# The VectorE loop of a graph layer, turned by half a pass

**Profile.** How to read it: one execution, slowest core, us unless ns; L and a number is a source line. 1 busy time by engine, 2 the same in 40 slices (tenths; PEclk the granted TensorE clock), 3 DMA queues, 4 the chain that set the end, 5 groups by cost and what they waited for, 6 DMA issues and landing times.

```text
span 2018.0 us, 37246 instructions
## 1 busy us (share of the span) xinstructions
PE 1717.6 (85%) x13479; PEld 1462.7 (72%) x13479; DVE 1274.1 (63%) x2904; ACT 448.0 (22%) x996; POOL 625.2 (31%) x539
## 2 busy tenths in 40 slices
PE   5668998989998999993687888888878877899998
PEld 4457777777776888882566776777767765788887
DVE  8578898898983121123788888888888876312212
ACT  0332223223220010002233222333222333200000
POOL 0024353534432000004455555555555500000000
PEclk9889999999999999996555555555655555899999
DMA  7902221221224444432233333333333330244441
GB/s 123 117 36 90 81 102 71 100 102 70 101 89 179 142 145 155 160 109 69 64 87 84 85 87 87 87 86 84 86 87 87 87 113 1 80 164 176 155 162 44
DMA packets 75841, 203.57 MB, mean 101 GB/s; under 512 B 37259, under 2 KB 51951, under 8 KB 66063
## 3 DMA queue, kind: packets, MB, share of 16 engines
q1 hardware_dynamic: 54671, 141.84, 21.7%
q0 software_dynamic: 20992, 59.37, 11.2%
HBM read 152.90 MB, written 53.57 MB: 102 GB/s over the span
## 4 chain that ended last, share of the span: by engine, by line
PE 73%; DVE 10%; issue 7%; ACT 3%; SPq 3%; another core or an unknown queue 2%; DVEq 1%; DMA 1%; ACTq 0%
PE bank L1223 27%; PE bank L1289 16%; PE bank L1167 10%; PE bank L1272 4%; PE bank L1159 4%; PE bank L1280 3%; PE bank L1345 2%; PE bank L1185 2%; PE bank L1156 2%; DVE big L806 2%; SPq L322 1%; PE bank L1176 1%; PE bank L1231 1%; DVE work L969 1%
## 5 line engine op out<-in xcount | busy, mean ns | idle before, releaser
L463 POOL DMA_INDIRECT ring<-attention_rows,work x420 | 397.2, 946 | 313.8 <-PE bank L1289 156.1
L1289 PE MATMUL bank<-work,ring 128*65 128x48 f32 x3360 | 392.7, 304 | 0.0
L1289 PEld LDWEIGHTS bank<-work,ring 128*65 128x65 f32 x3360 | 384.6, 225 | 8.1
L1223 PE MATMUL bank<-big,ring 128*128 128x256 f32 x1250 | 273.0, 379 | 1.4 <-DVE x_sb L832 1.4
L1223 PE MATMUL bank<-big 128*128 128x256 f32 x1250 | 272.9, 379 | 0.0
L1223 PEld LDWEIGHTS bank<-big,ring 128*128 128x128 f32 x1250 | 236.5, 190 | 33.8 <-DVE x_sb L832 2.2
L1223 PEld LDWEIGHTS bank<-big 128*128 128x128 f32 x1250 | 236.6, 190 | 31.7
L1167 PE MATMUL bank<-big 128*128 128x256 bf16 x1875 | 209.0, 273 | 14.6 <-ACT big L506 14.6
L1167 PEld LDWEIGHTS bank<-big 128*128 128x128 bf16 x1875 | 181.4, 98 | 39.0 <-ACT big L506 18.3
L1280 PE MATMUL bank<-work,ones 96*128 96x192 f32 x168 | 77.7, 562 | 113.7 <-DVE work L969 104.0
L1156 PE MATMUL bank<-work 128*128 128x100 bf16 x800 | 152.8, 210 | 22.0 <-DVE big L806 14.2
(11 more groups left out here) (210 smaller groups left out, 2149.1 us busy)
## 6 DMA issues: line engine op xcount, KB each, us to landing
adjacency<-big SPq DMA_DIRECT2D x25, 1600.0 KB, 5.2
ring<-adjacency SPq DMA_DIRECT2D x25, 1600.0 KB, 6.8
big<-adjacency SPq DMA_DIRECT2D x25, 1600.0 KB, 7.4
ring<-attention_rows,work POOLq DMA_INDIRECT x420
edge_rows<-edge_list SPq DMA_DIRECT2D x1, 4983.0 KB
x_sb<-in_x SPq DMA_DIRECT2D x1, 3072.0 KB
out_x<-xnT SPq DMA_DIRECT2D x24, 128.0 KB, 4.3
attention_rows<-ring SPq DMA_DIRECT2D x13, 135.0 KB, 2.2
```

The lines of the kernel that those rows point to most:

```text
L463: G.indirect_dma_start(out=rows[0:EP, s, c, 0:ZG], out_offset=None, in_=ztab[:, :], in_offset=bass.IndirectOffsetOnAxis(ap=idx[:, g, c:c + ...
L1223: ins = mm(bank[:, 0:D], slots[s][:, b, :], ybuf[:, b, :], start=(b == 0), stop=(b == NT - 1))
L1289: ins = mm(sum_banks[k % 3][0:FH, h * WIN:(h + 1) * WIN], rows[0:EP, s, c, h * FH:(h + 1) * FH], prob[:, k % 2, c, h * WIN:(h + 1) * WIN], ...
```

**Old kernel.**

| what | value |
|---|---|
| time, median of 3 runs | 2023.55 us (2021.65 to 2024.11) |
| the profiled execution | 2019.81 us |
| its span | 2018.0 us |
| PE busy | 1717.6 us (85%) |
| DVE busy | 1274.1 us (63%) |
| ACT busy | 448.0 us (22%) |
| GpSimd (POOL) busy | 625.2 us (31%) |
| PE's share of the chain that ended last | 73% |
| DVE's share of that chain | 10% |

**Reference program.**

```python
h = x @ W0                                   # layer 0
out = segment_sum(h[row] * (dinv[row] * dinv[col])[:, None], col) + b0
x1 = layernorm(x + relu(out))
# layer 1 (its two products with x1 start while layer 0 still runs)
agg = segment_sum(x1[src] * edge_weight[:, None], dst)
x2 = layernorm(x1 + agg @ W_rel.T + b_rel + x1 @ W_root.T)
# layer 2: attention over the edges; layer 3: as layer 0 with edge weights
```

**Modification.** DVE's order of work is turned. Before, the one-hots of both halves of pass i + 1 were built inside pass i, after the first additions, and the sums, the layer norm and the residual of former tiles came after both. Now the loop of pass i begins with the second half's one-hots of pass i itself; then six additions follow, then the first half's one-hots of pass i + 1 with the last two additions among them. So between the first half's and the second half's one-hots of one pass lie `sums0`, `normalise` and `residual`. The second half's one-hots of a pass beyond the last are no longer built, and one load of layer 1 waits for one count less. The semaphore waits of the one-hots on `c_quad` are gone, since the additions' own waits come first.

```diff
                 elif t == 2:
-                    sp.wait_ge(c_oh, nswb * (2 * NT) + 2)
+                    sp.wait_ge(c_oh, nswb * (2 * NT) + 1)
...
-            def free_half(i, h, first=False):
+            def digits_there(i, h):
                 dve.wait_ge(c_dig, i * 2 + (h + 1))
-                if not first:
-                    dve.wait_ge(c_quad, i * QUADS + (QUADS // 2 * (h + 1) - QUADS))
...
-            for h in range(2):
-                free_half(0, h, first=True)
-                one_hot_code(h)
-                one_hot_lo(h)
-                for j in range(3):
-                    weighted(0, h, j)
+            digits_there(0, 0)
+            one_hot_code(0)
+            one_hot_lo(0)
+            for j in range(3):
+                weighted(0, 0, j)
...
                     with dve.Fori(0, nswb) as r:
                         i = nswb * t + r
-                        for q in range(4):
-                            add_weights(t, i, q, r)
-                        free_half(i + 1, 0)
-                        one_hot_code(0)
-                        add_weights(t, i, 4, r)
-                        add_weights(t, i, 5, r)
-                        one_hot_lo(0)
-                        add_weights(t, i, 6, r)
-                        weighted(i + 1, 0, 0)
-                        add_weights(t, i, 7, r)
-                        for j in range(1, 3):
-                            weighted(i + 1, 0, j)
-                        free_half(i + 1, 1)
+                        digits_there(i, 1)
                         one_hot_code(1)
                         one_hot_lo(1)
                         for j in range(3):
-                            weighted(i + 1, 1, j)
+                            weighted(i, 1, j)
+                        for q in range(6):
+                            add_weights(t, i, q, r)
+                        digits_there(i + 1, 0)
+                        one_hot_code(0)
+                        add_weights(t, i, 6, r)
+                        one_hot_lo(0)
+                        add_weights(t, i, 7, r)
+                        for j in range(3):
+                            weighted(i + 1, 0, j)
                 if 1 <= t <= NT:
                     sums0(t - 1)
                     normalise(e0, t - 1, x_sb[:, t - 1, :])
                 if t >= 2:
                     residual(t - 2)
```

**Outcome.** New time over old: 1.0521, so slower.

The changed kernel took 2128.03 us (median of 8 runs, 2124.62 to 2131.21), the kernel before 2022.75 us on the same chip (8 runs, 2019.32 to 2025.28). The ratio is 1.0521, with a 95% interval of 1.051 to 1.0533. The profiled execution took 2127.65 us.

What follows compares the result with a forecast made beforehand. The prediction took layer 0's passes as bound by PE and DVE, both nearly full and waiting on each other in a ring. It summed 2023.5 + 76 + 25 to about 2124 us and predicted 2122 us, range 2085 to 2160.

Steps and rivals of the forecast that it cites:

- the one-hots become exposed, 3.97 us a pass: Layer 0 passes: second-half one-hots, formerly hidden in PE's aggregate, stand behind the residual, so the first addition begins 3.97 us later.
- DVE had nothing else ready while it built these one-hots in the aggregate: Before the change, during PE's aggregate: DVE's 4.74 us of second-half one-hots were hidden, with no other DVE work ready.
- 0.50 us of it comes back from six additions in a row: Mid-pass: PE's 0.50 us wait for an addition behind a one-hot goes, leaving about 3.5 us for each of 22 steps.
- the clock adds 1 to 1.5 us a pass, some 25 us: After PE's new idle gap in each pass: about 3 us of work at 1.2 GHz loses 1 to 1.5 us, some 25 in all.
- 76 + 25 = 101 us: Layer 0 slowdown: about 76 us from one-hots behind the residual over 22 steps, plus some 25 us from the lower clock.

**Why the prediction was right.**

**The main cause.** The kernel became 5.2% slower (2128.03 against 2022.75 us) because DVE's second-half one-hots, 4.7 us of work, were put behind a residual that can't run before the end of PE's aggregate. Before, they ran while PE was in that aggregate, hidden; after, DVE stood idle for 3.7 us in it, and PE then stood still for up to 4.7 us in each pass while DVE built them. A pass of layer 0 took 24.35 us instead of 19.21: 3.83 us more by the stall, and 1.31 us more by the lower clock of TensorE that follows it. With the residual alone moved behind the one-hots, and all else of the change kept, a pass took 19.28 us and the kernel 2007.66 us, 0.9973 times the kernel before on the same chip (2013.93 us).

**That the one-hots become exposed, 3.97 us a pass.** Right in mechanism and near in size. The first addition began 4.65 us after the residual's end, where it had been 0.77, so 3.88 us later. With PE's stall filled with extra matmuls, so that the clock stayed up, a pass took 23.04 us against 19.21 before, 3.83 us more. One reading beside this step was wrong: that DVE had nothing else ready while it built these one-hots in the aggregate. The sums and the layer norm of the tile before were ready, for in the changed kernel they ran there without a wait for PE, and PE's wait ahead of the transposes (10.5 us in 19 times from 240 to 600 us before) is gone. It gave nothing back, because the pass now hung on the chain from `relate` over the residual and the one-hots to the first addition.

**That 0.50 us of it comes back from six additions in a row.** This step failed. The new order alone, put into the kernel before, made it slower, 1.0138 times (2039.85 us): DVE waits for PE's quads ahead of the additions and among them, 2.56 us of a pass instead of 1.15, and the one-hot that had filled part of that time came later and delayed the layer norm and PE's transposes. Putting the old order back into the changed kernel made it faster, 1.0485 times the kernel before instead of 1.0521, though there the low clock also covered less work. In the changed kernel PE's 0.50 us wait in mid-pass is gone, but its quads run at the low clock there. At the full clock the wait did not go, it moved: from 0.50 us before the seventh quad to 0.39 us before the eighth, in the kernel with only the residual moved. The prediction looked at PE's wait and not at what the one-hot did for DVE.

**That the clock adds 1 to 1.5 us a pass, some 25 us.** Right in mechanism and size. The prediction took 3 us of work at the low clock in each pass; in the pass looked at it was 4.2 us. The granted clock was 0.50, that is 1.2 GHz, from about 460.3 to 467.1 us, while PE stood idle until 462.9 us, and the mean from 188 to 600 us was 0.90 instead of 1.00. With 34 extra matmuls in the stall the clock stayed at 1.00 and the kernel took 2090.16 us, 1.0388 times the kernel before; by the passes the clock's part is 1.31 us each, 29 us in all. The Trainium skill, page "TensorE: Matmul & The Clock Gate", section "HAM oscillation — how this bites in real kernels", describes a loop that waits in every step and so starts every burst of matmuls at the lower clock. The trace agrees, with 27 matmuls in 2 us at 0.50 where 43 and 44 ran in 2 us at 1.00 in the kernel with the filled stall.

**The sum.** Predicted were 76 + 25 = 101 us. The traces give 22 x 3.83 = 84 us for the exposed one-hots and 22 x 1.31 = 29 us for the clock. Against these stand 5.5 us at the end of the layer, which the prediction did not have: 84.3 + 28.8 - 5.5 = 107.6 us, beside a growth of the span of 107.8 us. This is the measured length of the passes split in three, not a second measurement of it. The medians differ by 105.3 us. The give-back of 0.50 us that did not come was worth 11 us over 22 passes; the unforeseen gain at the end cancelled half of it, and that is luck. So the time fell about 6 us from the predicted 2122 us with one step wrong and one absent.

**What to carry to other kernels.**

Before work is moved within an in-order engine, ask what the instruction ahead of its new place waits for: here a 0.9 us residual that had to wait for the end of another engine's longest stage put 4.7 us of independent work behind that stage. A piece of work that stands between paced operations may look like their delay and yet be well placed, because it fills the engine's waits: the new order of the additions, put alone into the kernel before, cost 1.1 us a pass. A stall that comes back in every pass can cost twice, once by its length and again by TensorE's lower clock in the work behind it; filling it with idle matmuls tells the two apart.

**What the hardware showed that was not expected.**

**A tensor_scalar of the layer norm that took ten times as long beside a memset.** These 5.5 us lie behind the last pass: the last two intervals between ACT's copies of `relate` took 12.48 us in the kernel before and 6.95 us in the changed one. In the kernel before, GpSimd's two memsets fell on the last two normalisations (timeline at the layer's end):

```profile
609.21 5.43 POOL L446 MEMSET big<- 128x6400 f32 x1 [19.24 <-PE bank L1167]
...
610.72 4.07 DVE L817 TENSOR_SCALAR x_sb<-u,mv,rstd 128x256 f32<-128x256 f32 x1
614.58 5.58 POOL L447 MEMSET big<- 128x6400 f32 x1
...
615.15 0.42 DVE L832 TENSOR_TENSOR x_sb<-x_sb,bias 128x256 f32<-128x256 f32 x1
...
617.67 2.63 DVE L817 TENSOR_SCALAR x_sb<-u,mv,rstd 128x256 f32<-128x256 f32 x1
```

The tensor_scalar of the layer norm, which takes 0.41 us elsewhere, took 4.07 and 2.63 us, and ended each time 0.15 us after the memset's end, while a tensor_tensor inside the second memset took its usual 0.42 us. PE's transposes waited for it. That is 5.9 us more than usual on the chain of waits. In the kernel before with the new order of the additions the two took 2.98 and 2.63 us beside the memsets, and the last two intervals 11.80 us. In the changed kernel the normalisation came before the first memset and the next one met only its last part:

```profile
719.57 0.42 DVE L815 TENSOR_SCALAR x_sb<-u,mv,rstd 128x256 f32<-128x256 f32 x1
721.71 5.43 POOL L446 MEMSET big<- 128x6400 f32 x1 [30.79 <-PE bank L1161]
...
726.69 0.59 DVE L815 TENSOR_SCALAR x_sb<-u,mv,rstd 128x256 f32<-128x256 f32 x1
```

The Trainium skill, page "SBUF — State Buffer", section "Who interferes with whom", says that VectorE's copies, casts and tensor_scalars can take a pair of ports shared with GpSimd, and that the one that comes second is then blocked until the other is done. The trace agrees in both normalisations of the kernel before.

The saved one-hots of the pass beyond the last have a part in it too: without them DVE reached the normalisation before the memset began. No run moved the memset alone.

**A quad whose end was seen late.** With six additions in a row (here in the kernel with only the residual moved), the sixth quad's last matmuls begin at 462.76 us and are modelled to end at 463.06, but ACT and DVE, which both wait for that quad, both start at 463.66:

```profile
462.76 0.30 PE L1155 MATMUL bank<-work 128*128 128x100 bf16 x3
463.05 0.22 PE L1152 MATMUL bank<-work 128*128 128x100 bf16 x1
...
463.66 0.63 DVE L804 SCALAR_TENSOR_TENSOR big<-big,ring,bank 128x400 f32<-128x400 f32 x1 [0.66 <-PE bank L1155]
...
464.35 0.22 PE L1152 MATMUL bank<-work 128*128 128x100 bf16 x1 [0.39 <-DVE big L804]
```

That is 0.60 us after the modelled end, where it was 0.03 us for the same quad in the kernel before (modelled end 463.60, ACT's eviction at 463.63). PE's wait before the eighth quad was 0.39 us, less than this, so by this count it comes from the lag. What holds the signal back no run here shows.
